# Last row tile of a sparse polynomial graph kernel: 842 columns selected by gather, 512 columns by match-and-replace and TensorE products

## The chip, the cores and the metric

The kernel runs on one core of one Trainium2 chip. Its engines are TensorE (PE in the profile, with its weight loads as PEld), VectorE (DVE), ScalarE (ACT), GpSimd (POOL) and SyncE (SP, which only issues DMAs here). The metric is the device time of one execution in microseconds (us), lower is better.

## The reference, cut to what matters

`x` is 1354 x 64, `adj` is 1354 x 1354, `theta` has two entries, `W` is 64 x 64.

```python
def _laplacian(A):
    d = jnp.sum(A, axis=-1)
    dinv = 1.0 / jnp.sqrt(d)
    return A * dinv[:, None] * dinv[None, :]
def _poly(A, theta):
    t = jax.nn.sigmoid(theta)
    P = jnp.eye(N)
    seg = P
    for i in range(theta.shape[0]):
        seg = seg @ A
        P = P + seg * t[i]
    return P
S = _laplacian(A)
S = _poly(S, theta)
S = _laplacian(S)
rank = jnp.argsort(jnp.argsort(-S, axis=-1), axis=-1)
S = S * jnp.where(rank < k, 1.0, 0.0)
x = S @ x
return x @ W.T + b
```

Ahead of this stands `h = relu(layernorm(x))`, and the result is added to `x`; k is 4. So each of the 1354 rows of a product of two 1354 x 1354 matrices is ranked, its four largest entries are kept, and these four weigh rows of `h @ W.T` (called `g` in the kernel) that are added to the row of the output.

## The kernel before, in words

The rows are cut into 10 full tiles of 128 rows (FULL = 10, P = 128) and a last one of 74 rows (LAST = 74, MAIN = 1280, NT = 11). For each tile PE multiplies the transposed left factor with the whole right factor, which lies in SBUF as a high part `A_hi` and a low part `A_lo` in the type fp32r. `three_passes` (lines 989 to 1002) makes the product of one block of 128 contraction rows: three matmuls (L1000 to L1002), and two (L995, L996) for the block in which the remainders are packed. One chunk of columns thus takes 10 x 3 + 2 = 32 matmuls, which add up in a PSUM bank. `U[0]` and `U[1]` are two PSUM tiles of three banks of 512 columns each; odd row tiles use `U[1]`, even ones `U[0]`.

A full tile r is copied by ACT (L561) and ranked by DVE (`rank`, lines 882 to 902): scaled (L887), its diagonal added (L890), the eight largest values of a row found (MAX8, L893) and their column numbers too (FIND_INDEX8, L900). POOL then gathers four rows of `g` from DRAM for each of the 128 rows, with four indirect DMAs (L456), into one of two buffers (in `scrap` or in `h`), and `add_terms(r)` (lines 872 to 880, four SCALAR_TENSOR_TENSOR at L879) adds them, weighted, to `y_out`. DVE runs `add_terms(r)` two tiles later, so that the gathers have landed.

The last tile (r = 10, 74 rows) goes another way. Its columns are made in three chunks, `CH_LAST` (L60), in this order: 330 to 842 (512 columns), 842 to 1354 (512) and 0 to 330 (330), each in a bank of `U[0]`. After each, DVE scales it straight out of PSUM into `V` (L937). Behind the first chunk DVE runs `add_terms(8)`, behind the second the diagonal (L943), a MAX8 over the first 1024 columns made (L946) and `add_terms(9)`; behind the third a MAX8 over its 330 columns (L949), a MAX8 over the 16 candidates (L951), a MEMSET (L953) that leaves four of the eight values found, and a MATCH_REPLACE8 over all 1358 columns (L955), which marks the four largest entries of each row. Three SCALAR_TENSOR_TENSOR (L958) then keep only the marked entries: 256, 640 and 458 columns, the groups of `CHOSEN` (L61). PE turns each group by transposes (L1113), ACT copies it to `LT` (L619), and PE multiplies it with rows of `g` that lie in SBUF as `g_nodes` (in `row_stage`), loaded at L387 and L388: 11 products at L1120, which run as 22 passes. DVE adds the sum to `y_out` (L961), and SP stores the 74 rows (L392). The other 1280 rows are stored by L390 once `add_terms(9)` is done.

Between the last chunk and the transposes PE runs `keep_busy(13)` (L1004 to L1008): 13 products of `ident` that nobody reads, 26 passes. The queues are written out by hand, and each engine runs its own in order: nothing overtakes a waiting instruction. PE's part is at lines 1102 to 1132, DVE's at 934 to 962, ACT's at 615 to 620, SP's at 385 to 393 and POOL's at 452 to 464.

Of the kernel before, what the change touches and what calls it, by code (L numbers as in the profile page):

```python
# [33 lines left out]
def poly_graph_kernel(nc, x, adj, theta, W, b, out):  # L34
    f32, f32r, u32 = mybir.dt.float32, mybir.dt.float32r, mybir.dt.uint32
    ALU, ACT, AX = mybir.AluOpType, mybir.ActivationFunctionType, mybir.AxisListType
# [20 lines left out]
    CH = [(c, min(c + 512, N)) for c in range(0, N, 512)]  # L57
    BLK = [range(c, min(c + 4, NB)) for c in range(0, NB, 4)]
    NC = len(BLK)
    CH_LAST = [(MAIN - 950, MAIN - 438), (MAIN - 438, N), (0, MAIN - 950)]  # L60
    CHOSEN = [range(0, 2), range(2, 7), range(7, NT)]  # L61
    SUMMED = {1: (), 2: (3,), 3: (4,), 4: (5, 6), 5: (7, 8), 6: (9, 10), 7: (11,)}
    RING = 3
    XR = 6
# [11 lines left out]
    with ctx:  # L76
        def sb(name, shape, dt=f32):
            return ctx.enter_context(nc.sbuf_tensor(name, shape, dt))

        def sem(name):  # L80
            return ctx.enter_context(nc.semaphore(name))
# [10 lines left out]

        prod = sb("prod", [P, XR, N])
        stream = [prod[:, i, :] for i in (4, 3, 5)]
        V = sb("V", [P, N + KEEP])
        vec_bc = sb("vec_bc", [P, N])
        y_out = sb("y_out", [P, NT, F])
        h = sb("h", [P, NT, F])
# [23 lines left out]
        top, top2 = ranked[:, 0:8], ranked[:, 8:24]  # L122
# [11 lines left out]
        replaced = prod_flat[0:LAST, 4 * N:5 * N + KEEP]  # L134
        chosen_T = LT[:, 0:NT * LAST]
        head_LT = LT[:, 0:8 * P].rearrange("p (a m q) -> p a m q", m=2, q=P)


# [7 lines left out]
        chosen_ps = [T[:, 0, 0:2 * LAST], T[:, 1, 0:5 * LAST], U[1][:, 0:4 * LAST]]  # L146
# [122 lines left out]
        def _(sp):  # L269
# [114 lines left out]

            sp.wait_ge(g_stored, 32)
            sp.wait_ge(mix_turned, FULL - 2)
            sp.dma_start(g_nodes[:, 0:FULL, :], g_dram[0:MAIN, :].rearrange("(k p) f -> p k f", p=P)).then_inc(g_loaded, 16)  # L387
            sp.dma_start(g_nodes[0:LAST, FULL, :], g_dram[MAIN:N, :]).then_inc(g_loaded, 16)  # L388
            sp.wait_ge(term_added, KEEP * FULL)
            sp.dma_start(full_tiles(out), y_out[:, 0:FULL, :]).then_inc(out_stored, 16)  # L390
            sp.wait_ge(last_added, 1)
# [4 lines left out]
        def _(pool):  # L396
# [69 lines left out]
        @block.scalar
        def _(act):
# [155 lines left out]
        def _(dve):  # L623
# [21 lines left out]
            v.memset(V[:, N:N + KEEP], ABSENT)  # L645
            v.memset(deg[:, :], 1.0).then_inc(cleared, 1)


# [283 lines left out]


            r = FULL
            for n, (c0, c1) in enumerate(CH_LAST):
                dve.wait_ge(tail_chunk, n + 1)
                v.tensor_tensor(V[0:LAST, c0:c1], U[r % 2][0:LAST, n * 512:n * 512 + c1 - c0], vec_bc[0:LAST, c0:c1],  # L937
                                ALU.mult).then_inc(slot_freed, 1)
                if n == 0:
                    add_terms(r - 2)  # L940
                if n == 1:
                    dve.wait_ge(slot_freed, r + 3)
                    v.scalar_tensor_tensor(V[0:LAST, r * P:N], ident[0:LAST, 0:LAST], diag[0:LAST, r:r + 1],  # L943
                                           V[0:LAST, r * P:N], ALU.mult, ALU.add).then_inc(V_ready, 1)
                    dve.wait_ge(V_ready, r + 1)
                    v.max(top2[0:LAST, 0:8], V[0:LAST, CH_LAST[0][0]:N]).then_inc(top_ready, 1)  # L946
                    add_terms(r - 1)
            dve.wait_ge(slot_freed, r + 4)
            v.max(top2[0:LAST, 8:16], V[0:LAST, 0:CH_LAST[2][1]]).then_inc(top_ready, 1)  # L949
            dve.wait_ge(top_ready, r + 2)  # L950
            v.max(top[0:LAST, :], top2[0:LAST, :]).then_inc(top_ready, 1)  # L951
            dve.wait_ge(top_ready, r + 3)
            v.memset(top[0:LAST, KEEP:8], ABSENT).then_inc(top_ready, 1)  # L953
            dve.wait_ge(top_ready, r + 4)
            v.match_replace(replaced, top[0:LAST, :], V[0:LAST, 0:N + KEEP], ABSENT).then_inc(V_ready, 1)  # L955
            dve.wait_ge(V_ready, r + 2)
            for c0, c1 in ((k[0] * P, min((k[-1] + 1) * P, N)) for k in CHOSEN):
                v.scalar_tensor_tensor(V[0:LAST, c0:c1], replaced[:, c0:c1], ABSENT, V[0:LAST, c0:c1],  # L958
                                       ALU.is_equal, ALU.mult).then_inc(chosen, 1)
            dve.wait_ge(last_summed, 1)  # L960
            v.scalar_tensor_tensor(y_out[0:LAST, r, :], last_ps, c_col[0:LAST, r:r + 1], y_out[0:LAST, r, :],  # L961
                                   ALU.mult, ALU.add).then_inc(last_added, 1)
# [2 lines left out]
        def _(pe):  # L965
# [23 lines left out]
            def three_passes(p, k, c0, c1, cols, at=None):  # L989

                at = c0 if at is None else at
                o = U[p][0:cols, at:at + c1 - c0]
# [11 lines left out]
            def keep_busy(n):  # L1004


                for _ in range(n):
                    mm.matmul(U[1][:, 0:P], ident[:, :], ident[:, :], start=True, stop=True)  # L1008

            pe.wait_ge(ident_ready, 1)  # L1010
            keep_busy(8)
# [90 lines left out]
            m = FULL  # L1102
            pe.wait_ge(Llo_ready, m - 2 + NC)
            pe.wait_ge(U_copied, m - 1)
            for n, (c0, c1) in enumerate(CH_LAST):
                for k in range(NT):
                    ins = three_passes(m % 2, k, c0, c1, LAST, at=n * 512)
                ins.then_inc(tail_chunk, 1)

            def turn_chosen(c):  # L1110
                pe.wait_ge(chosen, c + 1)
                for n, k in enumerate(CHOSEN[c]):
                    ins = mm.transpose(chosen_ps[c][0:rows(k), n * LAST:(n + 1) * LAST],  # L1113
                                       V[0:LAST, k * P:k * P + rows(k)], ident[0:LAST, 0:LAST])
# [19 lines left out]

_INS = ["x", "adj", "L0_gnn_theta", "L0_gnn_W", "L0_gnn_b"]
# [18 lines left out]
```

## Time and profile before

| | us |
|---|---|
| median of 3 runs | 242.97 |
| the three runs | 242.89, 242.97, 243.93 |
| the profiled execution, its own time | 243.16 |
| its span (first to last instruction) | 241.0 |
| PE busy | 235.2 (98%) |
| DVE busy | 188.7 (78%) |
| ACT busy | 91.7 (38%) |
| POOL busy | 64.6 (27%) |

The span is what the trace shows; the 2.16 us between span and own time lie around it. The profiled execution lies 0.19 us above the median. Busy shares are averages over the whole span. The change touches only the work on the last row tile, so what matters is the chain in the last 22 us, and there which engine each step waited for. A matmul's row has a duration that includes its way through the array; in a stream the next one starts earlier, so the cost of a stream is read from starts, or from the chain, which counts start to start.

### The profile page before, as it was taken

The numbers are of one execution on the slowest core, as the hardware profiler recorded it, in microseconds if no ns is written. First come the engines' busy times: TensorE is split into PE (matmuls) and PEld (weight loads), VectorE is DVE, ScalarE is ACT, GpSimd is POOL, SyncE is SP. The second block draws the span as 40 slices with busy tenths as digits, with TensorE's granted clock in tenths as the row PEclk, the third lists the DMA queues.
The fourth block names the chain that finished last, engine by engine and source line by source line (L and its number), as shares of the span: only waits on it lengthen the run. The fifth ranks groups of instructions, "written<-read, shape, count | busy, mean of one in ns | idle before, by whom it ended". The sixth has DMA issues, their size and how long they took to land.

```text
span 241.0 us, 3382 instructions
## 1 busy us (share of the span) xinstructions
PE 235.2 (98%) x1188; PEld 199.0 (83%) x1188; DVE 188.7 (78%) x306; ACT 91.7 (38%) x193; POOL 64.6 (27%) x71
## 2 busy tenths in 40 slices
PE   6999999999999999999999999999999999999994
PEld 6888888878898889889889888888988988966793
DVE  1598979999833979979879989979969897958373
ACT  3696894395417026044426225226222412020001
POOL 3000005600022700000000770563266076272400
PEclk9999999999999999999999999999999999999999
DMA  5989805553992842899467103103000000000110
GB/s 184 420 301 316 189 14 133 160 115 99 360 314 71 236 123 89 277 272 303 80 186 171 30 22 73 18 16 74 0 22 22 1 16 16 11 14 8 25 54 3
DMA packets 24546, 29.17 MB, mean 121 GB/s; under 512 B 15543, under 2 KB 19950, under 8 KB 24534
## 3 DMA queue, kind: packets, MB, share of 16 engines
q1 hardware_dynamic: 23142, 27.36, 38.5%
q0 software_dynamic: 1392, 1.66, 2.7%
q8 instruction: 6, 0.10, 0.1%
q14 instruction: 6, 0.05, 0.1%
HBM read 28.29 MB, written 0.71 MB: 120 GB/s over the span
## 4 chain that ended last, share of the span: by engine, by line
PE 94%; DMA 2%; DVE 2%; ACT 1%; issue 0%; SPq 0%
PE U L1000 28%; PE U L1001 27%; PE U L1002 27%; PE U L996 3%; PE U L995 3%; DMA row_stage<-in_adj_dram 2%; PE T L974 1%; PE U L1008 1%; DVE prod L955 1%; PE U L1074 1%; PE U L1120 1%; ACT prod L561 1%; PE U L982 1%; PE U L983 1%; PE U L987 1%; DVE V L958 0%
## 5 line engine op out<-in xcount | busy, mean ns | idle before, releaser
L1000 PE MATMUL U<-A_hi,L_lo 128*128 128x512 f32 (+3 forms) x321 | 118.4, 369 | 0.2 <-ACT prod L561 0.2
L1001 PE MATMUL U<-A_lo,L_hi 128*128 128x512 f32 (+3 forms) x321 | 118.1, 368 | 0.0
L1002 PE MATMUL U<-A_hi,L_hi 128*128 128x512 f32 (+3 forms) x321 | 118.1, 368 | 0.0
L1000 PEld LDWEIGHTS U<-A_hi,L_lo 128*128 128x128 f32 (+1 forms) x321 | 59.2, 185 | 11.2 <-ACT prod L561 0.4
L1001 PEld LDWEIGHTS U<-A_lo,L_hi 128*128 128x128 f32 (+1 forms) x321 | 59.1, 184 | 10.4
L1002 PEld LDWEIGHTS U<-A_hi,L_hi 128*128 128x128 f32 (+1 forms) x321 | 59.0, 184 | 10.4
L456 POOL DMA_INDIRECT scrap<-g_scratch,scrap x20 | 23.1, 1157 | 82.9 <-DVE scrap L900 78.3
L499 ACT ACTIVATE LT<-LT,s 128x128 f32<-128x128 f32 x80 | 24.3, 390 | 35.6 <-DVE LT L717 35.6
L456 POOL DMA_INDIRECT h<-g_scratch,scrap x20 | 23.4, 1172 | 13.3 <-DVE scrap L900 8.4
L561 ACT ACTIVATE prod<-U 128x1354 f32<-128x1354 f32 (+1 forms) x10 | 13.0, 1297 | 33.7 <-PE U L996 21.6
L821 DVE CUSTOM_DVE_ANT_0 prod<-prod,vec_bc 128x1354 f32<-128x1354 f32 (+1 forms) x15 | 23.4, 1559 | 2.0 <-DMA prod<-in_adj_dram 0.9
L717 DVE STREAM_TRANSPOSE LT<-row_stage 128x1280 f32<-128x1280 f32 x8 | 20.6, 2580 | 4.2 <-DMA row_stage<-in_adj_dram 3.9
L553 ACT ACTIVATE L_hi<-LT 128x1536 fp32r<-128x1536 f32 x8 | 11.9, 1487 | 27.3 <-DVE LT L771 20.9
L790 DVE TENSOR_TENSOR L_lo<-LT,L_hi 128x1280 fp32r<-128x1280 f32 x8 | 11.9, 1490 | 9.3 <-ACT L_hi L553 9.3
L887 DVE TENSOR_TENSOR V<-prod,vec_bc 128x1354 f32<-128x1354 f32 x10 | 15.6, 1560 | 3.4 <-ACT prod L561 3.0
L893 DVE MAX8 scrap<-V 128x8 f32<-128x1354 f32 x10 | 15.7, 1572 | 0.3
L900 DVE FIND_INDEX8 scrap<-scrap,V 128x8 uint32<-128x1354 f32 x10 | 15.6, 1562 | 0.0
L668 DVE TENSOR_TENSOR A_lo<-prod,A_hi 128x1354 fp32r<-128x1354 f32 x8 | 12.5, 1559 | 0.0
L996 PE MATMUL U<-A_lo,L_hi 94*128 94x512 f32 (+3 forms) x33 | 12.2, 369 | 0.0
L995 PE MATMUL U<-A_hi,L_hi 128*128 128x512 f32 (+3 forms) x33 | 12.0, 364 | 0.0
L481 ACT ACTIVATE A_hi<-prod 128x1354 fp32r<-128x1354 f32 x8 | 10.6, 1325 | 2.0 <-PE T L974 2.0
L1008 PE MATMUL U<-ident 128*128 128x128 f32 x56 | 9.2, 330 | 1.6 <-POOL ident L402 1.6
(147 smaller groups left out, 190.3 us busy)
## 6 DMA issues: line engine op xcount, KB each, us to landing
prod<-in_adj_dram SPq DMA_DIRECT2D x19, 677.0 KB, 4.9
row_stage<-in_adj_dram SPq DMA_DIRECT2D x32, 160.0 KB, 4.8
vec_bc<-vec_scratch SPq DMA_DIRECT2D x3, 677.0 KB, 4.0
row_stage<-in_adj_dram SPq DMA_DIRECT2D x2, 677.0 KB, 5.2
V<-in_adj_dram SPq DMA_DIRECT2D x2, 677.0 KB
prod<-in_adj_dram SPq DMA_DIRECT2D x2, 338.5 KB
row_stage<-in_adj_dram SPq DMA_DIRECT2D x32, 16.0 KB
V<-in_adj_dram SPq DMA_DIRECT2D x1, 338.5 KB
```

The lines of the kernel that those rows point to most:

```text
L456: nc.gpsimd.indirect_dma_start(gathered[q][0:nr, j, :], None, g_dram[:, :], bass.IndirectOffsetOnAxis(ap=index[0:nr, q, j:j + 1], axis=0)) ...
L499: ins = nc.scalar.activation(block, block, ACT.Copy, scale=s[:, k:k + 1])
L717: v.transpose(main[:, 0:MAIN].rearrange("p (k b j) -> p b k j", b=GROUPS, j=G), row_stage_flat[:, bass.ds(p * STAGE, MAIN)].rearrange("p ( ...
L821: v.tensor_tensor_reduce(out=scrap[0:rows(k), 0:N] if n == 0 and load in KEPT else tile, in0=tile, in1=vec_bc[0:rows(k), 0:N], scale=1.0, ...
L887: v.tensor_tensor(V[:, 0:N], prod[:, r % XR, :], vec_bc[:, 0:N], ALU.mult).then_inc(slot_freed, 1)
L893: v.max(top[:, :], V[:, 0:N]).then_inc(top_ready, 1)
L900: v.max_index(index[:, q, :], top[:, :], V[:, 0:N]).then_inc(index_ready, 1)
L995: mm.matmul(o, L_hi[:, p, MIX * P:MIX * P + cols], A_hi[:, MIX, c0:c1], start=False, stop=False)
L996: return mm.matmul(o, L_hi[0:kr, p, (MIX + 1) * P:(MIX + 1) * P + cols], A_lo[0:kr, MIX, c0:c1], start=False, stop=True)
L1000: mm.matmul(o, lo, A_hi[:, k, c0:c1], start=(k == 0), stop=False)
L1001: mm.matmul(o, hi, A_lo[:, k, c0:c1], start=False, stop=False)
L1002: return mm.matmul(o, hi, A_hi[:, k, c0:c1], start=False, stop=False)
```

## The change

`CH_LAST` now has four chunks in this order: columns 842 to 1354 (512 columns), 512 to 842 (330), 0 to 384 (384), all in `U[0]`, and 384 to 512 (128) in the first bank of `U[1]`. The sum of columns is 1354 as before, but there are 4 x 32 matmuls for it, where there were 3 x 32. The first two chunks, 842 columns, are called far here and the last 512 (`DENSE`) near.

For the far columns DVE finds the eight largest values of each row as two MAX8 and a MAX8 over their 16 results, then the column numbers with one FIND_INDEX8 over 842 columns, adds 512 to them, and makes the weights (value times `c_col`). POOL gathers four rows of `g` for each of the 74 rows with four more indirect DMAs. Which of the four far candidates are really among the four largest of the whole row is known only at the end: a MATCH_REPLACE8 over the 24 candidates marks them, one SCALAR_TENSOR_TENSOR sets the weights of the others to zero, and `add_terms(10)` adds the four gathered rows. The near 512 columns go the way of before: MATCH_REPLACE8 over 512 columns, two SCALAR_TENSOR_TENSOR of 256, four transposes, two copies on ACT and four products (8 passes). `keep_busy` has 12 products instead of 13, the 18.5 KB load of `g_nodes` (L388) is gone, and the other load has 4 blocks instead of 10.

```diff
-    CH_LAST = [(MAIN - 950, MAIN - 438), (MAIN - 438, N), (0, MAIN - 950)]
-    CHOSEN = [range(0, 2), range(2, 7), range(7, NT)]
+    DENSE = 4 * P
+    CH_LAST = [(N - 512, N, 0, 0), (DENSE, N - 512, 0, 512), (0, 3 * P, 0, 1024), (3 * P, DENSE, 1, 0)]
+    CHOSEN = [range(0, 2), range(2, 4)]
...
-            sp.dma_start(g_nodes[:, 0:FULL, :], g_dram[0:MAIN, :].rearrange("(k p) f -> p k f", p=P)).then_inc(g_loaded, 16)
-            sp.dma_start(g_nodes[0:LAST, FULL, :], g_dram[MAIN:N, :]).then_inc(g_loaded, 16)
+            sp.dma_start(g_nodes[:, 0:4, :], g_dram[0:DENSE, :].rearrange("(k p) f -> p k f", p=P)).then_inc(g_loaded, 16)
...
+            pool.wait_ge(index_ready, NT)
+            gather(0, LAST)
...
+            scale_last(0)
+            add_terms(r - 2)
+            dve.wait_ge(slot_freed, r + 2)
+            v.scalar_tensor_tensor(V[0:LAST, r * P:N], ident[0:LAST, 0:LAST], diag[0:LAST, r:r + 1],
+                                   V[0:LAST, r * P:N], ALU.mult, ALU.add).then_inc(V_ready, 1)
+            dve.wait_ge(V_ready, r + 1)
+            v.max(far_tops[:, 0:8], V[0:LAST, CH_LAST[0][0]:N]).then_inc(top_ready, 1)
+            scale_last(1)
+            dve.wait_ge(slot_freed, r + 3)
+            v.max(far_tops[:, 8:16], V[0:LAST, DENSE:CH_LAST[1][1]]).then_inc(top_ready, 1)
+            dve.wait_ge(top_ready, r + 2)
+            v.max(tops[:, 16:24], far_tops).then_inc(top_ready, 1)
+            dve.wait_ge(top_ready, r + 3)
+            v.max_index(index[0:LAST, 0, :], tops[:, 16:24], V[0:LAST, DENSE:N]).then_inc(far_index, 1)
+            dve.wait_ge(far_index, 1)
+            v.tensor_scalar(index[0:LAST, 0, :], index[0:LAST, 0, :], DENSE, None, ALU.add).then_inc(index_ready, 1)
+            v.tensor_scalar(far_weight, tops[:, 16:16 + KEEP], c_col[0:LAST, r:r + 1], None,
+                            ALU.mult).then_inc(far_weighed, 1)
+            add_terms(r - 1)
+            scale_last(2)
             dve.wait_ge(slot_freed, r + 4)
+            v.max(tops[:, 0:8], V[0:LAST, 0:3 * P]).then_inc(top_ready, 1)
+            scale_last(3)
+            dve.wait_ge(slot_freed, r + 5)
+            v.max(tops[:, 8:16], V[0:LAST, 3 * P:DENSE]).then_inc(top_ready, 1)
...
-            v.match_replace(replaced, top[0:LAST, :], V[0:LAST, 0:N + KEEP], ABSENT).then_inc(V_ready, 1)
+            v.match_replace(replaced, top[0:LAST, :], V[0:LAST, 0:DENSE], ABSENT).then_inc(V_ready, 1)
...
+            v.match_replace(found, top[0:LAST, :], tops, ABSENT).then_inc(far_found, 1)
+            dve.wait_ge(far_found, 1)
+            dve.wait_ge(far_weighed, 1)
+            v.scalar_tensor_tensor(weight[0:LAST, 0, :], found[:, 16:16 + KEEP], ABSENT, far_weight,
+                                   ALU.is_equal, ALU.mult).then_inc(weight_ready, 1)
+            dve.wait_ge(weight_ready, r + 1)
+            add_terms(r)
+            dve.wait_ge(term_added, KEEP * NT)
             dve.wait_ge(last_summed, 1)
...
-            pe.wait_ge(U_copied, FULL)
-            pe.wait_ge(g_loaded, 32)
-            keep_busy(13)
+            pe.wait_ge(g_loaded, 16)
+            keep_busy(12, at=2 * 512)
             turn_chosen(0)
             turn_chosen(1)
             multiply_chosen(0)
-            turn_chosen(2)
-            multiply_chosen(1)
-            multiply_chosen(2).then_inc(last_summed, 1)
+            multiply_chosen(1).then_inc(last_summed, 1)
```

On VectorE, before: from the last chunk of the last tile to the final addition. A row has the line, the operation, what it writes and reads, the shape, and the semaphores it waits for; `tail_chunk` is signalled by PE at the end of a chunk.

```order
L937 TENSOR_TENSOR V<-U0,vec_bc 74x330 [waits tail_chunk]
L949 MAX scrap<-V 74x8 [waits slot_freed]
L951 MAX scrap<-scrap 74x8 [waits top_ready]
L953 MEMSET scrap 74x4 [waits top_ready]
L955 MATCH_REPLACE prod<-scrap,V 74x1358 [waits top_ready]
L958 SCALAR_TENSOR_TENSOR V<-prod,V 74x256 [waits V_ready]
L958 SCALAR_TENSOR_TENSOR V<-prod,V 74x640
L958 SCALAR_TENSOR_TENSOR V<-prod,V 74x458
L961 SCALAR_TENSOR_TENSOR y_out<-U1,c_col,y_out 74x64 [waits last_summed]
```

And the same place on VectorE now, from the last chunk on (`gather_in0_0` to `gather_in0_3` are the landings of the four gathers):

```order
L945 TENSOR_TENSOR V<-U1,vec_bc 74x128 [waits tail_chunk]
L972 MAX prod<-V 74x8 [waits slot_freed]
L974 MAX scrap<-prod 74x8 [waits top_ready]
L976 MEMSET scrap 74x4 [waits top_ready]
L978 MATCH_REPLACE prod<-scrap,V 74x512 [waits top_ready]
L981 SCALAR_TENSOR_TENSOR V<-prod,V 74x256 [waits V_ready]
L981 SCALAR_TENSOR_TENSOR V<-prod,V 74x256
L983 MATCH_REPLACE prod<-scrap,prod 74x24
L986 SCALAR_TENSOR_TENSOR scrap<-prod 74x4 [waits far_weighed,far_found]
L884 SCALAR_TENSOR_TENSOR y_out<-scrap,y_out 74x64 [waits gather_in0_0,weight_ready]
...
L992 SCALAR_TENSOR_TENSOR y_out<-U1,c_col,y_out 74x64 [waits last_summed,term_added]
```

The steps up to the marking are the same on fewer columns; six instructions (the candidates' MATCH_REPLACE8, the weights, four terms) stand between the last marking of `V` and the final addition.

On TensorE, before: the end of the last chunk and what follows.

```order
L996 MATMUL U0<-A_lo,L_hi 74x330
L1008 MATMUL U1<-ident 128x128 [waits g_loaded,U_copied]
L1008 MATMUL U1<-ident 128x128 x12
L1113 MATMUL T<-ident,V 128x74 [waits chosen]
L1113 MATMUL T<-ident,V 128x74
L1113 MATMUL T<-ident,V 128x74 [waits chosen]
L1113 MATMUL T<-ident,V 128x74 x4
L1120 MATMUL U1<-row_stage,LT 74x64 [waits chosen_copied]
```

On TensorE now: the end of the third chunk, the start and end of the fourth, and what follows.

```order
L1027 MATMUL U0<-A_lo,L_hi 74x384
L1031 MATMUL U1<-A_hi,L_lo 74x128 [waits U_copied]
...
L1027 MATMUL U1<-A_lo,L_hi 74x128
L1039 MATMUL U1<-ident 128x128 [waits g_loaded]
L1039 MATMUL U1<-ident 128x128 x11
L1146 MATMUL T<-ident,V 128x74 [waits chosen]
L1146 MATMUL T<-ident,V 128x74
L1146 MATMUL T<-ident,V 128x74 [waits chosen]
L1146 MATMUL T<-ident,V 128x74
L1153 MATMUL U1<-row_stage,LT 74x64 [waits chosen_copied]
```

Four transposes are left of eleven, and 32 matmuls of 128 columns have come in ahead of the products of `ident`.

## Rows read from the trace of the kernel before

**Rows 1.** The page: the granted clock by slices, and the chain's shares by engine.

```profile
PEclk9999999999999999999999999999999999999999
PE 94%; DMA 2%; DVE 2%; ACT 1%; issue 0%; SPq 0%
```

**Rows 2.** The chain that ended last, from 218 us: start us, us, what.

```profile
219.65 0.23 PE U L1000
...
227.03 0.15 PE U L1000
...
231.68 0.17 PE U L996
...
231.87 0.51 DVE V L937
...
232.41 0.51 DVE scrap L949
...
232.94 0.18 DVE scrap L951
...
233.18 0.07 DVE scrap L953
...
233.28 1.64 DVE prod L955 x2
...
234.94 1.17 DVE V L958 x2
...
236.73 0.49 ACT LT L619
...
238.71 0.28 DVE y_out L961
```

**Rows 3.** TensorE in order of time: start us, us, engine, line, operation, tiles, shapes, count.

```profile
231.68 3.06 PE L1008 MATMUL U<-ident 128*128 128x128 f32 x26
...
236.15 0.54 PE L1113 MATMUL T<-ident,V 74*128 74x74 f32 x5 [0.39 <-DVE V L958]
...
237.26 1.41 PE L1120 MATMUL U<-row_stage,LT 128*74 128x64 f32 x18
```

**Rows 4.** VectorE in order of time, the last two full tiles and the last tile.

```profile
213.76 1.57 DVE L887 TENSOR_TENSOR V<-prod,vec_bc 128x1354 f32<-128x1354 f32 x1 [3.02 <-ACT prod L561]
...
218.82 0.23 DVE L898 TENSOR_SCALAR scrap<-scrap,c_col 128x4 f32<-128x4 f32 x1
...
219.03 1.56 DVE L900 FIND_INDEX8 scrap<-scrap,V 128x8 uint32<-128x1354 f32 x1
220.69 0.69 DVE L937 TENSOR_TENSOR V<-U,vec_bc 74x512 f32<-74x512 f32 x1
...
227.79 0.29 DVE L943 SCALAR_TENSOR_TENSOR V<-ident,diag,V 74x74 f32<-74x74 f32 x1
...
229.26 1.43 DVE L879 SCALAR_TENSOR_TENSOR y_out<-h,scrap,y_out 128x64 f32<-128x64 f32 x4
```

**Rows 5.** Lines 958 and 1120 by themselves: durations in ns (min/median/max), first and last start.

```profile
L958 DVE SCALAR_TENSOR_TENSOR V<-prod,V x3: 422/627/812, 234.9 to 236.0; 74x256 f32<-74x256 f32 x1, 74x640 f32<-74x640 f32 x1, 74x458 f32<-74x458 f32 x1
L1120 PE MATMUL U<-row_stage,LT x22: 222/230/278, 236.5 to 238.4; 128*74 128x64 f32 x20, 74*74 74x64 f32 x2
```

**Rows 6.** ScalarE in order of time: the first copy of a turned group.

```profile
235.86 0.29 ACT L619 ACTIVATE LT<-T 128x148 f32<-128x148 f32 x1 [22.24 <-PE T L1113]
```

**Rows 7.** GpSimd in order of time: three of the last eight gathers.

```profile
214.02 2.13 POOL L456 DMA_INDIRECT scrap<-g_scratch,scrap  x1 [0.30 <-issue]
...
221.38 0.94 POOL L456 DMA_INDIRECT h<-g_scratch,scrap  x1 [3.98 <-DVE scrap L900]
...
225.17 0.95 POOL L456 DMA_INDIRECT h<-g_scratch,scrap  x1 [0.30 <-issue]
```

**Rows 8.** Instructions on `scrap` from 218 us: the gathers, issue to landing.

```profile
DMA to landing us min/median/max: 2.4/2.4/2.8
```

More of the change, by code:

```diff
@@ L94, in poly_graph_kernel @@
         stream = [prod[:, i, :] for i in (4, 3, 5)]
-        V = sb("V", [P, N + KEEP])
+        V = sb("V", [P, N])
         vec_bc = sb("vec_bc", [P, N])
@@ L121, in poly_graph_kernel @@
         ranked = scrap[:, 4 * KEEP * F:4 * KEEP * F + 4 * 48].bitcast(f32)
-        top, top2 = ranked[:, 0:8], ranked[:, 8:24]
+        top = ranked[:, 0:8]
         weight = ranked[:, 24:32].rearrange("p (q j) -> p q j", j=KEEP)
@@ L133, in poly_graph_kernel @@
         g_nodes = row_stage[:, 1, 0:NT * F].rearrange("p (k f) -> p k f", f=F)
-        replaced = prod_flat[0:LAST, 4 * N:5 * N + KEEP]
-        chosen_T = LT[:, 0:NT * LAST]
+        replaced = prod_flat[0:LAST, 4 * N:4 * N + DENSE]
+        last_lists = prod_flat[0:LAST, 4 * N + DENSE:4 * N + DENSE + 72]
+        tops, found, far_tops = last_lists[:, 0:24], last_lists[:, 24:48], last_lists[:, 48:64]
+        far_weight = last_lists[:, 64:64 + KEEP]
+        chosen_T = LT[:, 0:4 * LAST]
         head_LT = LT[:, 0:8 * P].rearrange("p (a m q) -> p a m q", m=2, q=P)
@@ L145, in poly_graph_kernel @@
         T = ctx.enter_context(nc.psum_tensor("T", [P, 2, 512], f32))
-        chosen_ps = [T[:, 0, 0:2 * LAST], T[:, 1, 0:5 * LAST], U[1][:, 0:4 * LAST]]
+        chosen_ps = [T[:, i, 0:2 * LAST] for i in range(2)]
         last_ps = U[1][0:LAST, 512:512 + F]
@@ L191, in poly_graph_kernel @@
             sem("last_added"))
+        far_index, far_weighed, far_found = sem("far_index"), sem("far_weighed"), sem("far_found")
         out_stored = sem("out_stored")
@@ L644, in _ @@
             v.memset(vec_cols, 0.0)
-            v.memset(V[:, N:N + KEEP], ABSENT)
             v.memset(deg[:, :], 1.0).then_inc(cleared, 1)
@@ L934, in _, with scale_last @@
             r = FULL
-            for n, (c0, c1) in enumerate(CH_LAST):
+            def scale_last(n):
+                c0, c1, bank, at = CH_LAST[n]
                 dve.wait_ge(tail_chunk, n + 1)
-                v.tensor_tensor(V[0:LAST, c0:c1], U[r % 2][0:LAST, n * 512:n * 512 + c1 - c0], vec_bc[0:LAST, c0:c1],
+                v.tensor_tensor(V[0:LAST, c0:c1], U[bank][0:LAST, at:at + c1 - c0], vec_bc[0:LAST, c0:c1],
                                 ALU.mult).then_inc(slot_freed, 1)
[L939 to L947, printed above, removed]
@@ L948, in _ @@
-            dve.wait_ge(slot_freed, r + 4)
[L949 to L952, printed above, removed]
+            scale_last(0)
[3 more added lines that the diff above has]
+                                   V[0:LAST, r * P:N], ALU.mult, ALU.add).then_inc(V_ready, 1)
@@ L953, in _ @@
+            dve.wait_ge(slot_freed, r + 5)
+            v.max(tops[:, 8:16], V[0:LAST, 3 * P:DENSE]).then_inc(top_ready, 1)
+            dve.wait_ge(top_ready, r + 5)
+            v.max(top[0:LAST, :], tops).then_inc(top_ready, 1)
+            dve.wait_ge(top_ready, r + 6)
             v.memset(top[0:LAST, KEEP:8], ABSENT).then_inc(top_ready, 1)
-            dve.wait_ge(top_ready, r + 4)
-            v.match_replace(replaced, top[0:LAST, :], V[0:LAST, 0:N + KEEP], ABSENT).then_inc(V_ready, 1)
+            dve.wait_ge(top_ready, r + 7)
@@ L956, in _ @@
+            v.match_replace(replaced, top[0:LAST, :], V[0:LAST, 0:DENSE], ABSENT).then_inc(V_ready, 1)
             dve.wait_ge(V_ready, r + 2)
-            for c0, c1 in ((k[0] * P, min((k[-1] + 1) * P, N)) for k in CHOSEN):
+            for c0, c1 in ((k[0] * P, (k[-1] + 1) * P) for k in CHOSEN):
                 v.scalar_tensor_tensor(V[0:LAST, c0:c1], replaced[:, c0:c1], ABSENT, V[0:LAST, c0:c1],
                                        ALU.is_equal, ALU.mult).then_inc(chosen, 1)
+            v.match_replace(found, top[0:LAST, :], tops, ABSENT).then_inc(far_found, 1)
@@ L987, in block_one, with three_passes @@
                         mm.matmul(U[m][:, c0:c1], L_hi[:, m, P:2 * P], A_lo[:, 1, c0:c1], start=False, stop=False)
-            def three_passes(p, k, c0, c1, cols, at=None):
+            def three_passes(p, k, c0, c1, cols, at=None, bank=None):
                 at = c0 if at is None else at
-                o = U[p][0:cols, at:at + c1 - c0]
+                o = U[p if bank is None else bank][0:cols, at:at + c1 - c0]
                 if k == MIX:
@@ L1002, in three_passes, with keep_busy @@
                 return mm.matmul(o, hi, A_hi[:, k, c0:c1], start=False, stop=False)
-            def keep_busy(n):
+            def keep_busy(n, at=0):
                 for _ in range(n):
-                    mm.matmul(U[1][:, 0:P], ident[:, :], ident[:, :], start=True, stop=True)
+                    mm.matmul(U[1][:, at:at + P], ident[:, :], ident[:, :], start=True, stop=True)
             pe.wait_ge(ident_ready, 1)
@@ L1104, in _ @@
             pe.wait_ge(U_copied, m - 1)
-            for n, (c0, c1) in enumerate(CH_LAST):
+            for c0, c1, bank, at in CH_LAST:
+                if bank:
+                    pe.wait_ge(U_copied, FULL)
                 for k in range(NT):
-                    ins = three_passes(m % 2, k, c0, c1, LAST, at=n * 512)
+                    ins = three_passes(m % 2, k, c0, c1, LAST, at=at, bank=bank)
                 ins.then_inc(tail_chunk, 1)
@@ L1120, in multiply_chosen @@
                     ins = mm.matmul(last_ps, chosen_T[0:rows(k), k * LAST:(k + 1) * LAST], g_nodes[0:rows(k), k, :],
-                                    start=(k == 0), stop=(k == NT - 1))
+                                    start=(k == 0), stop=(k == 3))
                 return ins
-            pe.wait_ge(U_copied, FULL)
-            pe.wait_ge(g_loaded, 32)
-            keep_busy(13)
+            pe.wait_ge(g_loaded, 16)
+            keep_busy(12, at=2 * 512)
             turn_chosen(0)
```

## The prediction

> **What bounds the kernel now.** I read the page first, then the chain of waits, then each engine in order of time over the last 22 us. PE has 94% of the chain and a granted clock of 9 or more tenths in every slice [rows 1]: up to the last row tile this is a stream of matmuls, and the change leaves every instruction ahead of 219.65 us alone, the first chunk of the last tile (512 columns) included. What can be won lies behind. The second chunk (512 columns) runs from 219.65 to 227.03, 7.38 us; the third (330) from 227.03 to 231.85, 4.82 us [rows 2]. I call this end of the last chunk E. Behind E nothing runs but a serial tail that passes between engines: DVE scales (231.87), MAX8 (232.41), MAX8 of candidates (232.94), MEMSET (233.18), MATCH_REPLACE8 over 1358 columns (233.28), the marking of V (234.94), transposes on PE, ACT's copies (to 237.22), products (237.26), the final addition at 238.71 [rows 2]. So the tail is 238.71 - 231.85 = 6.86 us from E to the start of the final addition; what comes after (0.28 us and the last store) is unchanged. The question is what this tail becomes, and how far E moves.
>
> **How far E moves.** 32 matmuls of 512 columns take 7.38 us, 0.231 us each; 32 of 330 take 4.82, 0.151 each [rows 2]. That is 0.44 ns for a column. The new second chunk (330) then ends at 219.65 + 4.82 = 224.47. The third (384) costs 0.151 + 54 x 0.00044 = 0.174 each, 5.58 us, and ends at 230.05. Until here it is interpolation between two rows. The fourth has 128 columns, and no fp32r product this narrow is in the trace. From below: the same line carried on gives 0.151 - 202 x 0.00044 = 0.062 us each, 1.98 us. From above: the fp32 products of `ident`, 128 columns wide with 128 weight columns, take 3.06 / 26 = 0.118 us for each of two passes [rows 3], thus 3.77 us at one pass, and 7.53 us should such a product need both. Nearest is the stream with the same 74 weight columns: 18 passes in 1.41 us, one of which alone lasts 0.23 [rows 3, 5], so (1.41 - 0.23) / 17 = 0.069 from start to start, although only 64 columns move. A floor set by the weight load would look like this, and 128 columns have the same load. I take 0.070: 2.24 us, E = 232.29, or 0.44 later than before.
>
> The clock in this stretch is at its upper level in the page's row [rows 1]; the fourth chunk is bound by what stands between two matmuls. On that the Trainium skill, "TensorE: Matmul & The Clock Gate", section "Back-to-back issue gap", gives two figures for 128 columns: about 56 ns for a matmul alone, and about 81 ns in a stream where each has a weight load of its own. As an estimate from this page the chunk would take 1.8 or 2.6 us, and the kernel 240.7 or 241.5 us by the sum below; the second figure speaks against cutting the last chunk small.
>
> **The tail on DVE, from E.** In steps, start to start:
> - Scale 128 columns out of PSUM. 330 take 0.54 to the next start (231.87 to 232.41), and 512 against 330 show 0.69 against 0.51 [rows 2, 4], about 1 ns a column: 0.54 - 0.21 = 0.33.
> - MAX8 over 128: 330 take 0.53 to the next start, 16 take 0.24 (232.94 to 233.18); 0.51 - 0.18 over 314 columns is 1.05 ns a column [rows 2]: 0.32. MAX8 over 24 candidates: 0.25. MEMSET: 0.10, as before.
> - MATCH_REPLACE8 over 512: 1.66 for 1358 (233.28 to 234.94), less 846 x 1.04 ns: 0.78.
> - Two markings of 256. The three of before last 0.42, 0.81 and 0.63 alone, and the third starts 1.06 after the first [rows 5], so 0.09 of each is hidden behind the one before: 0.33 and 0.34.
> - Added: MATCH_REPLACE8 over 24 with its value load, 0.27 (the short MAX8 with 0.18, and some 0.08 to load), the weights 0.26 (a four-column operation lasts 0.23 [rows 4], and has a semaphore ahead), and `add_terms(10)`: four terms last 1.43 [rows 4], 1.46 with the wait behind them.
>
> With 0.02 from E to the first start the sum is 0.02 + 0.33 + 0.32 + 0.25 + 0.10 + 0.78 + 0.67 + 0.27 + 0.26 + 1.46 = 4.46 us. The MATCH_REPLACE8 and the marking have lost 0.88 and much of 1.17 us, the scaling and MAX8 0.42; 1.99 us of new work stands in line instead of PE, ACT and PE with DVE waiting.
>
> **The tail on PE, from E.** Filler is 24 passes of 0.118 = 2.82 from E - 0.17, so the transposes can't start before E + 2.65. The first group is marked at E + 2.22, the second at E + 2.56: now the filler ends last, and costs some 0.1 to 0.4 us here. Four transposes: five take 0.54 [rows 3], so 0.47, with the first copy begun by E + 3.0. Two copies of 0.29 [rows 6] end at E + 3.60; four passes of products take 3 x 0.069 + 0.23 = 0.44, so `last_summed` is there at about E + 4.1. A start-up like ACT's of before could add 0.2. DVE, at 4.46, decides with 0.15 to 0.35 us to spare. The removed transposes and 14 passes are covered by this and worth nothing more.
>
> **What is said to be hidden.** Behind the first chunk DVE has, from 220.69, the scaling (0.69), `add_terms(8)` (1.43 as its like), the diagonal (0.29) and a MAX8 of 512 (0.7) [rows 4], to about 223.8, before the chunk at 224.47. Then scale 330 (0.54), MAX8 (0.53), candidates (0.24), FIND_INDEX8 over 842 (1.56 for 1354 [rows 4], less 512 x 1.04 ns, 1.03, with load and gap 1.12) and the addition of 512 (0.26): the indices are there at 227.15. Weights and `add_terms(9)` end by 228.8, MAX8 of 384 at 231.2. The fourth chunk ends at 232.29, so all is covered by 1.1 us of idle DVE; with the lower bound of 0.062, by 0.8. The store of the full tiles leaves earlier than before. POOL: it started 221.38 - (219.03 + 1.56) = 0.79 us after its indices, and its gathers follow each other by (225.17 - 221.38) / 3 = 1.26 [rows 4, 7]: 227.94, and the fourth at 231.7. Landing is 2.4 to 2.8 us later [rows 8]: 234.1 to 234.5. DVE wants the first at E + 3.0 = 235.3 and the fourth at 236.4, so they are 1.9 to 2.3 us early, and nothing is queued behind them on POOL. Behind DVE's waits for them stands only the final addition, for which the last store waits.
>
> **Sum.** Tail 6.86 - 4.46 = 2.40 less, E 0.44 later: 1.96 us. The profiled execution had 243.16 of its own, which becomes 241.20; counted from the median, 242.97, it is 241.01. I say 241.1, 0.77% faster. Its own range is 240.7 (0.062 us a matmul and 0.2 off the DVE steps) to 241.7.
>
> **Rivals.**
> 1. *Narrow products are slower, as fp32 ones* (0.118 us, one pass). For: the only 128-column stream in the trace; against: its weights have 128 columns, not 74. E = 233.82, 1.97 later; 2.40 - 1.97 = 0.43 is left: 242.5 (from the median).
> 2. *On the other side: a narrow fp32r product costs a whole fp32 product*, 0.236 us, more than one of 512 columns. For: nothing below 330 columns shows that the fp32r rate holds; against: 330 and 512 lie on a line with nothing constant left over. The fourth chunk takes 7.53 us, E = 237.58, 5.73 later, less 2.40: 3.3 slower, 246.3. It decides from 0.131 us a matmul on, where the fourth chunk takes 4.20 us and E has moved by the 2.40 of the tail.
> 3. *The gathers come late.* One gather took 2.13 us while DVE ran a TENSOR_TENSOR with both inputs in SBUF (213.76 to 215.33) [rows 4, 7]. If all four did, the fourth would land 4 x 1.18 = 4.7 later, at 238.8, and the final addition would start at 239.2 in place of 238.71: 243.5. It decides from 2 us of delay on. Against: after 228.8 DVE has only short work, and the last four gathers of before took 0.94 or so.
> 4. *The change doesn't do what it says*: DVE's new steps fall behind the last chunk. This needs 1.1 us more of them than counted; each further 0.1 then costs 0.1. It ends between forecast and no gain.
>
> **How the numbers follow.** Chances: forecast 0.64, rival 1 0.12, rival 2 0.11, rival 3 0.07, rival 4 and the rest 0.06. A measurement of this kernel tells about 0.5% from no change, 1.21 us: 241.76 to 244.18 is no change. Faster: 0.60 of the forecast (0.04 has its end above 241.76) and 0.02 of the rest, 0.62. Same: 0.04 + 0.12 + 0.07 + 0.02 = 0.25. Slower: 0.11 + 0.02 = 0.13. The range must take in rival 1 and 3 to leave no more than 2 in 10 out: 240.7 to 243.6, with rival 2 outside.
>
> **What would show it.** In the profile after: the four chunks' starts, 4.8, 5.6 and 2.2 us for the last three; the mean distance of the 128-column matmuls (0.070; 0.118 or 0.236 for the rivals); DVE idle ahead of the fourth scaling (about 1.1, zero for rival 4); no idle ahead of the gathered terms (rival 3: DMA there); the final addition 4.5 us after E and with no wait for PE ahead of it. It is wrong if DVE waits for `last_summed` (PE's path is then longer than counted), or if E lies past 233.

## The result and the profile after

The changed kernel takes 240.56 us (median of 4 runs, 240.28 to 240.9) where the kernel before takes 243.0 (median of 4 beside it): ratio 0.9884, 95% interval 0.9863 to 0.9904, 1.2% faster. The forecast was 241.1, 0.77% faster, with a range from 240.7: the direction was right, the gain was 2.44 us instead of 1.9, and the time fell just below the range. The profiled execution after has 240.68 us of its own and a span of 238.9; before it was 243.16 and 241.0. In 27 of the 62 executions of the kernel before that stand beside the experiments below, the granted clock was 0.990 to 0.993 and the span 0.2 to 2.8 us longer than the usual 240.9 (25 of the 27 stand beside experiments 4 to 6), so there the ratios lean towards the changed kernels and the times themselves say more.

The chain of the kernel after, from the end of the third chunk on (start us, us, what), answers to [rows 2]:

```profile
229.81 0.18 PE U L1027
229.99 0.06 PE U L1031
...
232.05 0.09 PE U L1027
...
232.16 0.30 DVE V L945
...
232.48 0.30 DVE prod L972
...
232.80 0.19 DVE scrap L974
...
233.05 0.07 DVE scrap L976
...
233.14 0.76 DVE prod L978 x2
...
234.88 0.17 DVE scrap L986
...
235.07 0.29 DVE y_out L884
...
236.24 0.29 DVE y_out L884
...
236.55 0.28 DVE y_out L992
```

The last chunk ends (E) at 232.14, 0.29 us later than before, and behind it the chain has only DVE in it, no PE and no ACT. The final addition starts at 236.55, 4.41 us after E; before it was 6.86. VectorE in order of time shows what lies beside PE's work, and answers to [rows 4, 5]:

```profile
222.99 0.69 DVE L954 MAX8 prod<-V 74x8 f32<-74x512 f32 x1
224.43 0.50 DVE L945 TENSOR_TENSOR V<-U,vec_bc 74x330 f32<-74x330 f32 x1 [0.75 <-PE U L1027]
...
225.79 1.02 DVE L961 FIND_INDEX8 scrap<-prod,V 74x8 uint32<-74x842 f32 x1
...
227.06 1.44 DVE L884 SCALAR_TENSOR_TENSOR y_out<-h,scrap,y_out 128x64 f32<-128x64 f32 x4
230.03 0.55 DVE L945 TENSOR_TENSOR V<-U,vec_bc 74x384 f32<-74x384 f32 x1 [1.52 <-PE U L1027]
...
232.16 0.29 DVE L945 TENSOR_TENSOR V<-U,vec_bc 74x128 f32<-74x128 f32 x1 [0.99 <-PE U L1027]
```

DVE is idle for 0.75, 1.52 and 0.99 us ahead of the three last scalings: all of the new ranking work is covered. There is no idle time ahead of the four added terms, so the gathers were there. On TensorE, in order of time, the fourth chunk's start, its last matmul, the filler, the transposes and the products, against [rows 3]:

```profile
229.82 0.23 PE L1031 MATMUL U<-A_hi,L_lo 128*74 128x128 f32 x1
...
231.88 0.23 PE L1027 MATMUL U<-A_lo,L_hi 94*74 94x128 f32 x1
231.95 2.89 PE L1039 MATMUL U<-ident 128*128 128x128 f32 x24
234.68 0.42 PE L1146 MATMUL T<-ident,V 74*128 74x74 f32 x4
235.42 0.75 PE L1153 MATMUL U<-row_stage,LT 128*74 128x64 f32 x8 [0.31 <-ACT LT L625]
```

From the first to the last of the 32 matmuls pass 2.06 us, 0.0665 from start to start. The products end at 236.17, and DVE comes to the final addition 0.38 later. On GpSimd, in order of time, the gathers of 74 rows behind the last of 128 rows, against [rows 7]:

```profile
225.13 0.94 POOL L460 DMA_INDIRECT h<-g_scratch,scrap  x1 [0.30 <-issue]
227.32 1.37 POOL L460 DMA_INDIRECT scrap<-g_scratch,scrap  x1 [1.25 <-DVE scrap L963]
228.99 1.34 POOL L460 DMA_INDIRECT scrap<-g_scratch,scrap  x1 [0.30 <-issue]
...
232.27 1.33 POOL L460 DMA_INDIRECT scrap<-g_scratch,scrap  x1 [0.30 <-issue]
```

And of the eight gathers from 218 us on, issue to landing, against [rows 8]:

```profile
DMA to landing us min/median/max: 2.3/3.1/3.3
```

Fewer rows take longer: 1.34 us on POOL against 0.94, and the four gathers of 74 rows land 3.1 to 3.3 us behind their issue, where those of 128 rows had 2.4 to 2.8. The fourth, issued at 232.27 and landed 3.1 later, is there at 235.4, 0.8 us before DVE takes it at 236.24.

So the span fell by 2.16 us (2.1 by the page's rounded spans): 6.86 - 4.41 = 2.45 from the tail, less 0.29 for E. But the time fell by 2.48, for the part outside the span went from 2.16 to 1.78 us.

### The profile page after: what moved, and what is told of

It is laid out like the page before. It is cut to its first block, busy times and chain, and to the rows that moved or that the text cites. A ratio compares the mean times of both kernels' runs of the same rounds, so it can differ in the third digit from the quotient of the medians.

```text
span 238.9 us, 3420 instructions
## 1 busy us (share of the span) xinstructions
PE 233.4 (98%) x1197; PEld 199.4 (83%) x1197; DVE 190.5 (80%) x319; ACT 90.7 (38%) x192; POOL 70.0 (29%) x75
## 3 DMA queue, kind: packets, MB, share of 16 engines
q0 software_dynamic: 1648, 1.74, 3.0%
## 4 chain that ended last, share of the span: by engine, by line
PE 82%; DVE 9%; DMA 4%; issue 2%; ACT 1%; SPq 1%; DVEq 0%
PE U L1031 24%; PE U L1032 24%; PE U L1033 24%; DMA prod<-in_adj_dram 2%; PE U L1027 2%; PE U L1026 2%; DMA row_stage<-in_adj_dram 2%; DVE A_lo L673 1%; PE T L1005 1%; DVE V L722 1%; DVE L_hi L704 1%; DVE L_lo L701 1%; PE U L1039 1%; DVE A_lo L677 1%; PE U L1105 1%
## 5 line engine op out<-in xcount | busy, mean ns | idle before, releaser
L1031 PE MATMUL U<-A_hi,L_lo 128*128 128x512 f32 (+5 forms) x331 | 119.9, 363 | 0.3 <-ACT prod L567 0.3
L1033 PE MATMUL U<-A_hi,L_hi 128*128 128x512 f32 (+5 forms) x331 | 119.7, 362 | 0.0
L1032 PE MATMUL U<-A_lo,L_hi 128*128 128x512 f32 (+5 forms) x331 | 119.6, 362 | 0.0
L1031 PEld LDWEIGHTS U<-A_hi,L_lo 128*128 128x128 f32 (+1 forms) x331 | 60.8, 184 | 10.5 <-ACT prod L567 0.6
L1032 PEld LDWEIGHTS U<-A_lo,L_hi 128*128 128x128 f32 (+1 forms) x331 | 60.6, 183 | 9.8
L1033 PEld LDWEIGHTS U<-A_hi,L_hi 128*128 128x128 f32 (+1 forms) x331 | 60.5, 183 | 9.9
L460 POOL DMA_INDIRECT scrap<-g_scratch,scrap x24 | 28.5, 1186 | 84.7 <-DVE scrap L905 77.9
L559 ACT ACTIVATE L_hi<-LT 128x1536 fp32r<-128x1536 f32 x8 | 11.9, 1486 | 23.7 <-DVE LT L776 18.5
L1027 PE MATMUL U<-A_lo,L_hi 94*128 94x512 f32 (+5 forms) x34 | 12.3, 364 | 0.0
L1026 PE MATMUL U<-A_hi,L_hi 128*128 128x512 f32 (+5 forms) x34 | 12.2, 358 | 0.0
L432 POOL TENSOR_TENSOR prod<-y_out,mean 128x704 f32<-128x704 f32 x1 | 1.4, 1396 | 30.9 <-DVE mean L754 30.9
```

Source lines behind the costliest of these rows:

```text
L460: nc.gpsimd.indirect_dma_start(gathered[q][0:nr, j, :], None, g_dram[:, :], bass.IndirectOffsetOnAxis(ap=index[0:nr, q, j:j + 1], axis=0)) ...
```

## The experiments

Each is compared with the kernel before run beside it. "Outside" is a run's own time less its span; where a kernel had one run, it has no interval.

**1. Is what lies outside the span the program's or chance?** The changed kernel again:

> The changed kernel again, word for word, to place its time and what of it lies outside the span (1.78 us in the profiled execution, 2.16 us before). If the 0.4 us outside the span belong to the change: ratio 0.990 again, time minus span 1.7 to 1.8 us here and 2.1 to 2.2 us in the kernel before run beside it. If they are chance of one session: ratio 0.9915, and the same time outside the span in both.

Measured: 240.51 us (240.43 to 240.58), ratio 0.9892 (0.9877 to 0.9908), outside 1.7 to 1.8 us in each of 4 runs. The kernel before again:

> The kernel before, word for word, as a run of its own, so that its span is seen beside its time several times. Ratio 1.000. If what lies outside the span belongs to the program, it is 2.1 to 2.2 us in every run; if it is chance, it spreads over 1.7 to 2.2 us.

Measured: 243.02 us, ratio 1.0008 (0.9993 to 1.0023); outside 2.08 to 2.17 us in 12 runs. It is no chance: each program has its own value, within some 0.05 us. The two profiles of the changed kernel also differ by up to 0.2 us in when things happen ahead of the tail (E at 231.96 in the repeat, 232.14 above), but not in the tail.

**2. The split of the near columns.**

```diff
-    CH_LAST = [(N - 512, N, 0, 0), (DENSE, N - 512, 0, 512), (0, 3 * P, 0, 1024), (3 * P, DENSE, 1, 0)]
+    CH_LAST = [(N - 512, N, 0, 0), (DENSE, N - 512, 0, 512), (0, DENSE, 0, 1024)]
```

(with one MAX8 over 512 columns, a MEMSET in place of the second list of eight, and PE's wait for `U_copied` kept ahead of the filler)

> The changed kernel with its last 512 columns in one chunk of 512 instead of 384 and 128; all else as in the changed kernel. Theory (the split pays because scaling and MAX8 of 384 columns run beside the 128-column products): the last chunk ends 0.3 us earlier, the tail gets two times 384 ns longer, 0.8 us: net 0.5 us slower than the changed kernel, about 241.1 us, ratio 0.992. Rival (the 32 extra matmuls cost as much as the split hides): within 0.2 us of the changed kernel.

Measured: 241.02 us, ratio 0.9925 (0.9903 to 0.9947), 0.5 slower than the changed kernel. Its chain:

```profile
231.76 0.69 DVE V L945
...
232.50 0.69 DVE prod L970
...
236.96 0.28 DVE y_out L990
```

The tail is 236.96 - 231.74 = 5.22 us, 0.81 longer, of which the earlier end of the products gives 0.3 back. The split is worth what the theory gave it. Of the 2.5 us won it accounts for 0.5, and the part outside the span for 0.38; the other 1.6 is what is left for the rest of the change, above all gathering the 842 far columns, and no run has that by itself.

**3. Who decides the end: DVE's additions or PE's products?**

```diff
-            add_terms(r)
-            dve.wait_ge(term_added, KEEP * NT)
+            dve.wait_ge(weight_ready, r + 1)
```

> The changed kernel without adding the four gathered rows at the end (the gathered part of the last 74 rows is left out of the output); the gathers are still issued. Theory: the chain of VectorE ends the kernel by only 0.3 to 0.4 us ahead of TensorE's products, so of the 1.45 us of the four additions 0.35 us are won, about 240.2 us, and VectorE then waits for the products. Rival (the additions are the whole bound): 1.4 us are won, 239.1 us.

Measured: 240.33 us, ratio 0.9882 (0.9866 to 0.9898), 0.2 less than the changed kernel run beside it. VectorE in order of time:

```profile
232.30 0.29 DVE L945 TENSOR_TENSOR V<-U,vec_bc 74x128 f32<-74x128 f32 x1 [0.99 <-PE U L1026]
...
236.45 0.28 DVE L991 SCALAR_TENSOR_TENSOR y_out<-U,c_col,y_out 74x64 f32<-74x64 f32 x1 [1.28 <-PE U L1152]
```

Without 1.45 us of additions DVE waits 1.28 for PE, and the tail is 236.45 - 232.28 = 4.17 in place of 4.41: a gain of 0.24 where 0.35 was expected. The additions at the end cost no more than that, as they lie beside the transposes, copies and products.

**4. The filler.**

```diff
-            keep_busy(12, at=2 * 512)
+            keep_busy(8, at=2 * 512)
```

> The changed kernel with 8 products of ident as filler instead of 12, so that it ends 0.95 us earlier. In the changed kernel the filler holds the transposes back until 2.5 us behind the last chunk, 0.3 us after the first group is marked. Theory: VectorE's chain decides, so the time doesn't move (240.5 us), and the products end 0.1 to 0.4 us earlier. Rival (TensorE's clock falls without cover): the products take longer, and VectorE waits for them.

Measured: 240.43 us (240.38 to 240.57), ratio 0.986 (0.982 to 0.990; the kernel before had a median of 243.83 beside it, so the time itself says more). TensorE in order of time:

```profile
231.69 2.00 PE L1039 MATMUL U<-ident 128*128 128x128 f32 x16
234.14 0.69 PE L1146 MATMUL T<-ident,V 74*128 74x74 f32 x4 [0.45 <-DVE V L981]
234.93 0.76 PE L1153 MATMUL U<-row_stage,LT 128*74 128x64 f32 x8
```

The filler now ends ahead of the marking, the products are done at 235.69, 0.2 us earlier counted from E, and eight passes last as long as before, 0.76 us. The time doesn't move. In the changed kernel the filler was the last to release the transposes, at no price.

**5. What of the change moves the part outside the span?** The gathers added to the kernel before:

```diff
                     gather(q, P)
+            pool.wait_ge(term_added, KEEP * (FULL - 1))
+            gather(0, LAST)
```

> The kernel before, and POOL gathers four times 74 rows more behind its loop, as in the changed kernel (into a buffer that is free; nobody uses them). For the time outside the span, which is 2.1 us in every run of the kernel before and 1.75 us in every run of the changed one: if POOL's later end brings the difference, it is 1.75 us here; if not, 2.1 us. The span stays 240.9 us.

Measured: 242.63 us with a span of 240.9: outside 1.73. The kernel before beside it had 2.07 to 2.14 in 11 runs. Two small edits alone:

> The kernel before with two small edits of the change: three more semaphores (unused) and without the 18.5 KB load of the last rows of g, so that the last 74 rows of the output are computed with other numbers in their last block. If one of the two brings the difference outside the span: 1.75 us; if neither, 2.1 us. The span stays 240.9 us.

Measured: 243.39 with a span of 241.3: outside 2.09, no effect. And the changed kernel without the gathers:

> The changed kernel without the four gathers of the last tile and without adding them (the gathered part of the last 74 rows is left out). If the gathers bring the difference outside the span: 2.1 us here and about 240.7 us in all; if not, 1.75 us, 240.3 us. The span is that of the run without the additions, 238.5 us, since nothing waited for the gathers there.

Measured: 240.65 with a span of 238.5: outside 2.15. So it hangs on the gathers, in both kernels. The rows of DMA queues give a hint. First the kernel before once more (b_again), then the same with the gathers, then the changed kernel without them (queue, kind: loads, MB, share):

```profile
q8 instruction: 6, 0.10, 0.2%
q14 instruction: 6, 0.05, 0.1%
```

```profile
q0 software_dynamic: 1648, 1.74, 3.5%
q8 instruction: 6, 0.10, 0.2%
q14 instruction: 7, 0.06, 0.1%
```

```profile
q0 software_dynamic: 1392, 1.66, 3.2%
q8 instruction: 6, 0.10, 0.2%
q14 instruction: 6, 0.05, 0.1%
```

With the gathers there is one more load of instructions. Is it POOL's work at the end, or its code? Late work with little code, behind the loop of the kernel before:

```diff
+            pool.wait_ge(chosen, 3)
+            nc.gpsimd.memset(spare[:, :], 0.0)
```

> The kernel before, and POOL waits behind its loop until VectorE has marked the last group (about 236.6 us), then does one small MEMSET; no gathers. For the time outside the span (2.1 us before, 1.75 us with gathers behind the loop). Theory A (POOL's long idle wait at the end costs it): 1.75 us here. Theory B (it is the amount of POOL's code or its gathers): 2.1 us. Span 240.9 us in both.

Measured: 243.12 with a span of 240.9: outside 2.22, 6 loads. Theory A falls: a MEMSET at 236.53 us doesn't help. Code without gathers, ahead of the loop:

```diff
+            for i in range(16):
+                nc.gpsimd.memset(spare[:, i:i + 1], 0.0)
```

> The kernel before, with 16 one-column MEMSETs in POOL's program ahead of its gather loop, where POOL has time; no gathers and no work behind the loop. Theory A: 2.1 us outside the span. Theory B1 (the layout or amount of POOL's code, of which the row of instruction loads shows 7 instead of 6 with the gathers): 1.75 us, with 7 loads in that row. Theory B2 (the number of gathers): 2.1 us.

Measured: 243.48 with a span of 241.8: outside 1.68, 7 loads. (The span is longer here by what lies ahead of the last tile, and one run can't say whether that is the edit's.) The same 16 MEMSETs behind the loop, in 12 runs:

> The kernel before, with 16 one-column MEMSETs in POOL's program behind its gather loop. Theory (the amount of POOL's code sets what lies outside the span): 7 instruction loads in the second row of them instead of 6, 1.75 us outside the span in every run against 2.1 beside it, the same span, so ratio 0.9985. Rival (the single looks of earlier were chance): 2.1 us and ratio 1.000.

Measured: outside 1.69 to 1.77 us in 12 runs, against 2.06 to 2.15 in 17 runs of the kernel before beside it; 7 loads; ratio 0.9964 (0.9942 to 0.9986), an interval with the expected 0.9985 at its edge. Its spans, 240.8 to 241.3, are those of the nine executions beside it with the higher clock, 240.7 to 241.2; the other eight, at the lower clock, pull the ratio down. And in place of the gathers in the changed kernel:

> The changed kernel without the gathers of the last tile and without adding them (that part of the last 74 rows is left out), and the 16 MEMSETs behind POOL's loop in their place. Without the MEMSETs 2.15 us lay outside the span. Theory: 1.75 us now, with 7 loads. Rival (it takes the gathers themselves): 2.15 us.

Measured: 240.18 with a span of 238.4: outside 1.78, 7 loads. Sixteen small instructions more on POOL, with no gather, move this part by 0.37 us, in both kernels. Each of them is also executed, so code that is only there and never runs was not tried.

**6. How late may the gathers come, and is there something better?** 970 columns gathered, 384 by match-and-replace:

```diff
-    DENSE = 4 * P
-    CH_LAST = [(N - 512, N, 0, 0), (DENSE, N - 512, 0, 512), (0, 3 * P, 0, 1024), (3 * P, DENSE, 1, 0)]
-    CHOSEN = [range(0, 2), range(2, 4)]
+    DENSE = 3 * P
+    CH_LAST = [(N - 512, N, 0, 0), (DENSE, N - 512, 0, 512), (0, 2 * P, 0, 1024), (2 * P, DENSE, 1, 0)]
+    CHOSEN = [range(0, 2), range(2, 3)]
```

(with 8 products of `ident` as filler instead of 12, which experiment 4 showed to cost and gain nothing)

> The changed kernel with 970 columns gathered and 384 by match-and-replace (last chunks 512, 458, 256, 128; 8 products of ident). VectorE's tail gets shorter by 0.13 (MATCH_REPLACE8) and 0.13 us (marking), but the indices come 2.0 us later, at 229.1 us. Gathers of 74 rows follow each other by 1.65 us and land 3.2 us after issue: the fourth at 237.5 us, 1.6 us after VectorE wants it. Theory: the additions wait for the gathers, about 241.8 us. Rival (landing is earlier, as for 128 rows): 240.2 us.

Measured: 242.22 us, ratio 0.9944 (0.9927 to 0.996), 0.4 above the 241.8 expected. VectorE in order of time:

```profile
236.56 0.28 DVE L884 SCALAR_TENSOR_TENSOR y_out<-scrap,y_out 74x64 f32<-74x64 f32 x1 [0.59 <-DMA scrap<-g_scratch,scrap]
238.20 0.28 DVE L884 SCALAR_TENSOR_TENSOR y_out<-scrap,y_out 74x64 f32<-74x64 f32 x1 [1.36 <-DMA scrap<-g_scratch,scrap]
238.52 0.28 DVE L992 SCALAR_TENSOR_TENSOR y_out<-U,c_col,y_out 74x64 f32<-74x64 f32 x1
```

The third and fourth terms wait 0.59 and 1.36 us for their gathers, 1.95 in all. What rival 3 of the prediction priced, gathers that come late, thus exists. It is nearer than the 2 us of delay that the prediction named: in the changed kernel the fourth gather has 0.8 us to spare. Then with gathers of 128 rows:

```diff
-            gather(0, LAST)
+            gather(0, P)
```

> The same, but each gather fetches 128 rows instead of 74 (rows 74 to 127 with the indices of tile 8, never used). Theory (a gather of 74 rows takes 1.34 us on POOL and one of 128 rows 0.94): the fourth lands at about 235.6 us, just ahead of VectorE at 235.9, and the kernel takes 0.27 us less than the changed one, 240.2 us. Rival (the last four gathers are slow for another reason than their 74 rows): as with 74 rows, 241.8 us.

Measured: 240.26 us (240.17 to 240.56), ratio 0.9868 (0.9843 to 0.9893). GpSimd and the end of VectorE:

```profile
229.52 0.94 POOL L460 DMA_INDIRECT scrap<-g_scratch,scrap  x1 [3.44 <-DVE scrap L963]
...
233.28 0.94 POOL L460 DMA_INDIRECT scrap<-g_scratch,scrap  x1 [0.30 <-issue]
```

```profile
232.19 0.29 DVE L945 TENSOR_TENSOR V<-U,vec_bc 74x128 f32<-74x128 f32 x1 [0.66 <-PE U L1027]
...
234.83 1.45 DVE L884 SCALAR_TENSOR_TENSOR y_out<-scrap,y_out 74x64 f32<-74x64 f32 x4
236.32 0.28 DVE L992 SCALAR_TENSOR_TENSOR y_out<-U,c_col,y_out 74x64 f32<-74x64 f32 x1
```

The tail is 236.32 - 232.17 = 4.15 us, 0.26 less than the changed kernel's, nothing waits, and the median is 0.25 below that of experiment 1. By the times it is the fastest version that gives the reference's result; by the ratios alone the two intervals overlap. The longer gathers by themselves, in the changed kernel:

> The changed kernel, but the four gathers of the last tile fetch 128 rows instead of 74 (rows 74 to 127 with the indices of tile 8, never used). POOL 0.94 us each instead of 1.34, the fourth landed 2 us earlier; VectorE never waited for them, so the time stays: 240.5 us. Together with the kernel with 384 columns it tells how much of 240.26 us comes from the columns. Rival (DMAs of the gathers disturb the last steps): up to 0.2 us faster.

Measured: 240.83 us (240.51 to 240.99), ratio 0.9875 (0.9839 to 0.9912). The tail is 4.41 us, the same to the hundredth, and the median 0.3 above that of experiment 1 comes from ahead of the last chunk; the rival's gain isn't there. So the gain of the version with 384 columns comes from the columns, and the longer gathers only make it possible. This profile's landings are 2.4 to 2.8 us behind issue again; in the changed kernel the gathers of 74 rows had 3.1 to 3.3.

## Why the prediction missed its range, by its own steps

- **Step that failed: the sum's carry-over from span to time.** It made "its own 243.16" into 241.20 by taking off what the chain loses, and so held the 2.16 us outside the span to be fixed. They became 1.78, 0.38 of the 0.54 us that were missed; E and the tail give the rest. Experiments 1 and 5 show that the part belongs to the program, that some more instructions on POOL move it whether they gather or not, and that one late instruction doesn't; why they do stays open. With this term the forecast would have been 240.7, and without the 0.38 the kernel would have taken about 240.9, inside the range. This share of the gain is luck: the idea of the change has nothing to do with it.
- **How far E moves.** The third chunk was forecast at 5.58 us and took 5.59. The fourth was taken at 0.070 us a matmul, from the fp32 stream with 74 weight columns; it was 0.067, 2.15 us in place of 2.24. The chunks ahead of it began 0.06 earlier than before, which the prediction had put at nothing and which is less than two profiles of one kernel differ. Rivals 1 and 2 (0.118, 0.236) are refuted. The two figures cited of the Trainium skill, "TensorE: Matmul & The Clock Gate", section "Back-to-back issue gap", lie on both sides: 56 ns is too little here and 81 too much.
- **The tail on DVE.** 4.46 forecast, 4.41 measured. The step that was furthest off is the weights, 0.26 forecast and 0.19 measured.
- **The tail on PE.** `last_summed` was forecast at E + 4.1 to 4.3; the products ended at E + 4.03, and experiment 3 shows the final addition at E + 4.17 where they decide. The filler does end last of what the transposes wait for, and experiment 4 shows that this costs nothing.
- **What is hidden.** The indices were forecast at 227.15 and came at 227.02, DVE's idle time ahead of the fourth scaling at 1.1 and was 0.99. The gathers were mis-sized twice: a distance of 1.26 us and a landing of 2.4 to 2.8, both from gathers of 128 rows, where those of 74 rows have 1.65 and 3.1 to 3.3. So the fourth landed at 235.4 and not at 234.1 to 234.5, and of the slack, forecast at 1.9 to 2.3 us, 0.8 was left. That was enough here; experiment 6 shows the price when it is used up.
- **The range.** Its lower end stood 0.4 us under the forecast and took in only the doubt about matmuls and DVE steps. No doubt was allotted to the part outside the span, for which one profiled execution was at hand.

## What to carry to other kernels

When the last step of a kernel is a serial chain over several engines, give the chain only the data that arrives last, and let work with long latency (here index, gather, weight) run for what arrived earlier, as long as its slack is counted to the last landing. Cut the last piece of a stream small as long as its instructions still get shorter with it: here 128 columns still paid at 0.067 us each. A forecast made from the span should treat what lies outside it as a term of its own.

## What the runs showed of the hardware that was not expected

- The time outside the span (first to last instruction) depends on POOL's program: 2.06 to 2.15 us with the code of before, 1.69 to 1.77 with 16 small instructions more behind its loop, and the row of instruction loads goes from 6 to 7 with it. Why it makes the end shorter was not tried. The kernel of experiment 2 has POOL's program of the changed kernel, 8 loads and 1.70 to 1.78 us: the row counts more than POOL's code, and an eighth load brings nothing further. The Trainium skill, "Runtime: NRT & Kernel Launch", section "Instruction fetch mechanics", says that an engine's sequencer fetches its instructions by DMA of its own in blocks of 256. One more load for 16 more instructions agrees with fetching by blocks, the size of which no row here shows; that the end of the program waits for such a block in the kernel before is a guess that no run here shows.
- A gather of 74 rows keeps POOL for 1.34 us and one of 128 rows for 0.94, and it moves more packets. The queue's row has 1648 packets in the changed kernel, 1520 with gathers of 128 rows and 1392 without the four gathers:

```profile
q0 software_dynamic: 1520, 1.79, 3.4%
```

  That is 64 packets for 74 rows and 32 for 128. Padding a gather to the full 128 rows made it faster (only these two sizes were run, and the reason was not looked for).
- fp32r matmuls of 128 columns with 74 weight columns run 0.0665 us from start to start, near the 0.062 of the line through 330 and 512 columns, though nothing narrower than 330 had been in the trace.
